# An attention loop of two tiles on TensorE, with GpSimd copying each tile's rows to a buffer of its own

## The edit

TensorE's loop over the attention covers two tiles in place of four. For each tile GpSimd copies the rows of queries (128 columns) and of keys (192 columns) of each head from the loaded pair to one of two buffers of a tile, as 32-bit words of two bf16 values; TensorE reads these. A load of rows waits for GpSimd's copies in place of TensorE's scores and stands before the load of `x_tile` in the queue. The mask has five kinds in place of three, so that its place can be computed from the pair. Several later buffers share the memory of the new ones.

```diff
-        mask = sb("mask", [P, 3 * BLOCKS * WIN], BF16)
+        mask = sb("mask", [P, 5 * BLOCKS * WIN], BF16)
...
-        early = sb("early", [P, 4 * EXPERTS])
+        early = sb("early", [P, PART // 2])
...
-        q_rows, k_rows = ([flat.rearrange("p (h t) -> p h t", h=HEADS) for flat in flats] for flats in (q_flat, k_flat))
+        q_pairs, k_pairs = ([flat[0:ROWS, 0:PART // 2].rearrange("p (h t) -> p h t", h=HEADS) for flat in flats]
+                            for flats in ((early, hid_flat), (xT, prod_flat)))
+        TILE_KEYS = P + 2 * W
+        tile_rows = sb("tile_rows", [P, HEADS * (P + TILE_KEYS)])
+        own_rows = [tile_rows[:, p * HEADS * P // 2:(p + 1) * HEADS * P // 2] for p in range(2)]
+        key_rows = [tile_rows[:, HEADS * P + p * HEADS * TILE_KEYS // 2:HEADS * P + (p + 1) * HEADS * TILE_KEYS // 2]
+                    for p in range(2)]
+        q_words, k_words = ([v[0:ROWS].rearrange("p (h t) -> p h t", h=HEADS) for v in rows] for rows in (own_rows, key_rows))
+        q_rows, k_rows = ([v.bitcast(BF16)[0:ROWS].rearrange("p (h t) -> p h t", h=HEADS) for v in rows]
+                          for rows in (own_rows, key_rows))
...
+                if i + 1 < PAIRS:
+                    sp.wait_ge(rows_ready, 4 * i)
+                    rows(i + 1)
                 x_load(2 * i, 0)
-                if i + 1 < PAIRS:
-                    sp.wait_ge(scores_done, 2 * GROUPS * i)
-                    rows(i + 1)
                 x_load(2 * i + 1, 1)
...
-            def b1_operands(i, first, last):
-                for p in range(2):
-                    t = 2 * i + p
-                    mid_values(t, p)
+            def copy_rows(t, j, k):
+
+                p, u = k % 2, k // 2
+                if p == 0:
+                    pool.wait_ge(rows_in[u], 64 * (j + 1))
+                need(pool, scores_done, GROUPS * (t - 1))
+                hold(pool)
+                at = p * (P // 2)
+                nc.gpsimd.tensor_copy(q_words[p], q_pairs[u][:, :, at + W // 2:at + W // 2 + P // 2]).then_inc(rows_ready, 1)
+                nc.gpsimd.tensor_copy(k_words[p], k_pairs[u][:, :, at:at + TILE_KEYS // 2]).then_inc(rows_ready, 1)
+
+            def b1_operands(j, first, last):
+                for k in range(4):
+                    t, i, p = 4 * j + k, 2 * j + k // 2, k % 2
                     edge_values(t + 1, i + p, 1 - p)
+                    if not (last and k > 0):
+                        copy_rows(t + 3, j + (k + 3) // 4, (k + 3) % 4)
+                    if not (last and k == 3):
+                        mid_values(t + 1, 1 - p)
+            copy_rows(0, 0, 0)
+            copy_rows(1, 0, 1)
             edge_values(0, 0, 0)
-            over_pairs(pool, PAIRS, b1_operands)
+            mid_values(0, 0)
+            copy_rows(2, 0, 2)
+            over_pairs(pool, NQ, b1_operands)
...
-            def scores(t, j, k, half):
+            def scores(t, i, p, half):
...
-                p, u = k % 2, k // 2
-                kind = j % 2 if k == 0 else 1 + j % 2 if k == 3 else 1
-                mask_at = bass.ds(kind * (BLOCKS * WIN), BLOCKS * WIN)
+                mask_at = bass.ds((i % 4 + p) * (BLOCKS * WIN), BLOCKS * WIN)
                 if half == 0:
-                    pe.wait_ge(rows_in[u], 64 * (j + 1))
+                    pe.wait_ge(rows_ready, 2 * (t + 1))
...
-                                                  q_rows[u][:, 4 * g + h, p * P + (b + 1) * W:p * P + (b + 2) * W],
-                                                  k_rows[u][:, 4 * g + h, p * P + b * W:p * P + b * W + WIN],
+                                                  q_rows[p][:, 4 * g + h, b * W:(b + 1) * W],
+                                                  k_rows[p][:, 4 * g + h, b * W:b * W + WIN],
...
-            def b1_pe(j, first, last):
-                for k in range(4):
-                    t, p = 4 * j + k, k % 2
-                    following = (t + 1, j + k // 3, (k + 1) % 4)
-                    more = not (last and k == 3)
+            def b1_pe(i, first, last):
+                for p in range(2):
+                    t = 2 * i + p
+                    following = (t + 1, i + p, 1 - p)
+                    more = not (last and p == 1)
...
-            over_pairs(pe, NQ, b1_pe)
+            over_pairs(pe, PAIRS, b1_pe)
```

More of the change, by code:

```diff
@@ L149, in attention_and_product_keys @@
         x1T = hid_flat[:, 2048:2560]
-        r2 = sb("r2", [P, 4, P])
-        y2 = sb("y2", [P, 4, P])
+        r2 = tile_rows[:, 0:512].rearrange("p (a d) -> p a d", a=4)
+        y2 = tile_rows[:, 512:1024].rearrange("p (a d) -> p a d", a=4)
         x3 = two("x3", [P, 4, P + 1])
@@ L174, in attention_and_product_keys @@
         q_shift = sb("q_shift", [P, PH])
-        keys_scaled = sb("keys_scaled", [P, PH, KEYS])
-        keys_shifted = sb("keys_shifted", [P, PH, KEYS])
-        w_sim = sb("w_sim", [P, PH * KEYS])
+        keys_scaled = tile_rows[:, 1024:1536].rearrange("p (a k) -> p a k", a=PH)
+        keys_shifted = tile_rows[:, 1536:2048].rearrange("p (a k) -> p a k", a=PH)
+        w_sim = tile_rows[:, 2048:2560]
         c_rows = sb("c_rows", [P, PH * KEYS], BF16)
@@ L191, in attention_and_product_keys @@
         limits = two("limits", [P, PK_HEADS, 10])
-        rel_exp = two("rel_exp", [P, PH, KEYS])
+        rel_exp = [tile_rows[:, 2560 + 512 * p:3072 + 512 * p].rearrange("p (a k) -> p a k", a=PH) for p in range(2)]
         def halves(flat):
@@ L229, in attention_and_product_keys @@
         rows_in = two_sems("rows_in")
+        rows_ready = sem("rows_ready")
         x_in = two_sems("x_in")
@@ L760, in b1_pe @@
                     values(t, p, 0)
-                    if not (first and k == 0):
+                    if not (first and p == 0):
                         attn_out(t - 1, 1 - p, GROUPS * t + 3)
@@ L846, in similarities @@
                 need(pe, masked, 2 * (t - 1))
-                nc.tensor.matmul(ps[:, p, :], xT_tile[p][:], w_sim[:], start=True, stop=False, skip_group_check=True)
+                nc.tensor.matmul(ps[:, p, :], xT_tile[p][:], w_sim, start=True, stop=False, skip_group_check=True)
                 nc.tensor.matmul(ps[:, p, :], row_heads[:], c_rows[:], start=False, stop=True, skip_group_check=True
@@ L1006, in rel_exps @@
                 need(a, left_ready, t - 1)
-                nc.scalar.activation(rel_exp[p][:].rearrange("p a k -> p (a k)"), ps[:, p, :], ACT.Exp
+                nc.scalar.activation(rel_exp[p].rearrange("p a k -> p (a k)"), ps[:, p, :], ACT.Exp
                                      ).then_inc(relexp_done, 1)
@@ L1016, in _ @@
             a.wait_ge(w_sim_done, 1)
-            copy(w_sim[:], ps[:, 6, :]).then_inc(w_sim_copied, 1)
+            copy(w_sim, ps[:, 6, :]).then_inc(w_sim_copied, 1)
             a.preload_act_table_set(TABLES)
@@ L1054, in _ @@
             m = mask[:].rearrange("p (b c) -> p b c", c=WIN)
-            V.tensor_copy(m, bcast(ps[:, 2, 0:WIN], 1, 3 * BLOCKS)).then_inc(mask_ready, 1)
+            V.tensor_copy(m, bcast(ps[:, 2, 0:WIN], 1, 5 * BLOCKS)).then_inc(mask_ready, 1)
             v.wait_ge(mask_ready, 1)
             V.memset(m[:, 0, 0:W], MASKED).then_inc(mask_ready, 1)
-            V.memset(m[:, 3 * BLOCKS - 1, 2 * W:WIN], MASKED).then_inc(mask_ready, 1)
+            V.memset(m[:, 5 * BLOCKS - 1, 2 * W:WIN], MASKED).then_inc(mask_ready, 1)
             def shift(t, p, half):
@@ L1133, in ln1_apply @@
                 v.wait_ge(ln_step, 2 * n + 1)
-                V.tensor_tensor(y2[:], y2[:], bcast(ln1_g_all[:], 1, 4), ALU.mult).then_inc(ln_step, 1)
+                V.tensor_tensor(y2, y2, bcast(ln1_g_all[:], 1, 4), ALU.mult).then_inc(ln_step, 1)
                 v.wait_ge(ln_step, 2 * n + 2)
@@ L1137, in ln1_apply @@
                 need(v, x1T_done, n - 1)
-                V.tensor_tensor(x1[q], y2[:], bcast(ln1_b_all[:], 1, 4), ALU.add).then_inc(x1_done, 1)
+                V.tensor_tensor(x1[q], y2, bcast(ln1_b_all[:], 1, 4), ALU.add).then_inc(x1_done, 1)
             def ln2_stats(n, q):
@@ L1142, in ln2_stats @@
                 v.wait_ge(x1b2_done, n + 1)
-                V.tensor_tensor(r2[:], ps[:, 3, :].rearrange("p (a d) -> p a d", a=4), x1_b2[q][:], ALU.add
+                V.tensor_tensor(r2, ps[:, 3, :].rearrange("p (a d) -> p a d", a=4), x1_b2[q][:], ALU.add
                                 ).then_inc(r2_done, 1)
@@ L1151, in ln2_apply @@
                 v.wait_ge(r2_normed, n + 1)
-                V.tensor_tensor(r2[:], r2[:], bcast(ln2_g_all[:], 1, 4), ALU.mult).then_inc(r2_scaled, 1)
+                V.tensor_tensor(r2, r2, bcast(ln2_g_all[:], 1, 4), ALU.mult).then_inc(r2_scaled, 1)
                 v.wait_ge(r2_scaled, n + 1)
@@ L1155, in ln2_apply @@
                 need(v, x3_done, n)
-                V.tensor_tensor(r3, r2[:], x_lnb[q][:], ALU.add).then_inc(r3_done, 1)
+                V.tensor_tensor(r3, r2, x_lnb[q][:], ALU.add).then_inc(r3_done, 1)
             def ln3_stats(n):
@@ L1258, in split_constants @@
```

(2 more changed lines are left out.)

## What the kernel has to compute

```python
def _sliding_attn(q, k, v, w):                    # q = k = v = src split into heads, w = 32
    qc = q.reshape(B, Hh, nc, w, d)               # blocks of 32 queries
    kc = kp[:, :, idx, :]                         # for each block its 96 keys: one window back, one on
    vc = vp[:, :, idx, :]
    scores = jnp.einsum('bhcqd,bhckd->bhcqk', qc, kc)
    valid = (jnp.abs(rel) <= w) & (k_pos >= 0) & (k_pos < S)
    p = jax.nn.softmax(jnp.where(valid[None, None], scores, jnp.float32(-1000000000.0)), axis=-1)
    return jnp.einsum('bhcqk,bhckd->bhcqd', p, vc)

def _L0_attn_ref(src, ...):
    x = _layernorm(src + attn, ln1_g, ln1_b)
    ff = jnp.maximum(x @ W1 + b1, 0.0) @ W2 + b2
    return _layernorm(x + ff, ln2_g, ln2_b)

x = _layernorm(x + _L0_attn_ref(x, ...))
x = _layernorm(x + _L0_ffn_ref(x, ...))           # the product-key layer
```

## Baseline

| | before |
|---|---|
| time, median of 3 runs | 853.34 us |
| the profiled execution: its time | 846.28 us |
| the profiled execution: its span | 844.4 us |
| TensorE matmul busy | 568.5 us (67%) |
| VectorE busy | 592.4 us (70%) |
| ScalarE busy | 351.6 us (42%) |
| GpSimd busy | 381.5 us (45%) |
| granted TensorE clock, mean | 0.864 of full speed |
| moved by DMA | 65.72 MB |
| attention, from the first scores to the last | 27 to 343 us |

### Profiler output for the unedited kernel

How to read it: one execution, slowest core, us unless ns; L and a number is a source line. 1 busy time by engine, 2 the same in 40 slices (tenths; PEclk the granted TensorE clock), 3 DMA queues, 4 the chain that set the end, 5 groups by cost and what they waited for, 6 DMA issues and landing times.

```text
span 844.4 us, 42026 instructions
## 1 busy us (share of the span) xinstructions
PE 568.5 (67%) x17769; PEld 476.6 (56%) x17799; DVE 592.4 (70%) x1860; ACT 351.6 (42%) x549; POOL 381.5 (45%) x559
## 2 busy tenths in 40 slices
PE   0656547565566467778784557778777777777775
PEld 0455546555555356545553437667667666667665
DVE  6544535444444255669997678979999999999983
ACT  4333414343323234435553242444544454555441
POOL 7000000000000000235564157868888888888982
PEclk9977868877767688889997667989999999999998
DMA  6684545354635242100000012212232322222221
GB/s 205 160 218 116 139 126 121 79 120 104 179 73 123 71 104 51 45 13 14 25 13 1 7 34 57 66 40 63 65 71 62 73 63 62 62 62 65 63 61 37
DMA packets 45630, 65.72 MB, mean 78 GB/s; under 512 B 5712, under 2 KB 37712, under 8 KB 42960
## 3 DMA queue, kind: packets, MB, share of 16 engines
q1 hardware_dynamic: 45520, 64.04, 30.5%
HBM read 36.49 MB, written 8.65 MB: 53 GB/s over the span
## 4 chain that ended last, share of the span: by engine, by line
PE 34%; DVE 34%; issue 26%; DMA 2%; POOL 2%; DVEq 1%; SPq 1%; another core or an unknown queue 1%; ACT 1%; POOLq 0%; ACTq 0%
PE ps L719 9%; PE ps L734 6%; DVE top L1286 5%; PE ps L699 4%; DVE wq_sb L1317 4%; PE ps L709 3%; PE ps L862 3%; DVE prod L1341 3%; PE ps L883 3%; DVE r L1123 3%; DVE hid L1332 2%; DVE best L1297 2%; DVE stats L1103 2%; DVE r_x L1326 2%; PE ps L871 2%
## 5 line engine op out<-in xcount | busy, mean ns | idle before, releaser
L904 ACT ACTIVATE arena<-ps 128x512 f32<-128x512 f32 x128 | 71.6, 595 | 199.6 <-PE ps L719 199.3
L523 POOL COPY v_mid<-x_tile 128x128 f32<-128x128 f32 x32 | 10.4, 325 | 223.5 <-DVE kept L1089 223.1
L883 PE MATMUL ps<-up_sb,prod 128*128 128x128 f32 x512 | 79.7, 318 | 46.8 <-DVE prod L1341 46.5
L883 PEld LDWEIGHTS ps<-up_sb,prod 128*128 128x128 f32 x512 | 73.5, 225 | 53.1 <-DVE prod L1341 53.1
L862 PE MATMUL ps<-arena,hid 128*32 128x32 f32 x8192 | 82.3, 201 | 25.6 <-issue 21.7
L1067 DVE TENSOR_REDUCE row_max<-ps 128x8 f32<-128x768 f32 x64 | 61.1, 955 | 54.5 <-PE ps L709 54.5
L862 PEld LDWEIGHTS ps<-arena,hid 128*32 128x32 f32 x8192 | 77.4, 113 | 30.9 <-issue 23.2
L734 PE MATMUL ps<-v_mid,arena 128*32 128x9 f32 x2048 | 47.0, 185 | 62.2 <-issue 62.2
L719 PE MATMUL ps<-ident,arena 128*128 128x128 f32 x512 | 84.3, 319 | 3.2 <-issue 2.8
L734 PE MATMUL ps<-v_edge,arena 128*32 128x9 f32 x2048 | 57.2, 187 | 34.5 <-issue 34.4
L632 POOL TENSOR_TENSOR wq_sb<-wq_sb,rel_exp 128x1024 f32<-128x1024 f32 x32 | 76.2, 2381 | 8.5 <-POOL rel_exp L628 7.2
(11 more groups left out here) (155 smaller groups left out, 1292.6 us busy)
## 6 DMA issues: line engine op xcount, KB each, us to landing
arena<-r_x SPq DMA_DIRECT2D x128, 128.0 KB, 2.4
early<-terms SPq DMA_DIRECT2D x16, 360.0 KB
xT<-terms SPq DMA_DIRECT2D x16, 360.0 KB
hid<-terms SPq DMA_DIRECT2D x16, 360.0 KB
prod<-terms SPq DMA_DIRECT2D x16, 360.0 KB
x_tile<-in_x_wrapped SPq DMA_DIRECT2D x32, 128.0 KB, 7.0
x<-in_x SPq DMA_DIRECT2D x8, 256.0 KB, 2.8
xT_tile<-xT SPq DMA_DIRECT2D x32, 64.0 KB, 1.9
```

Of the source, the lines that this page charges most:

```text
L883: mm = nc.tensor.matmul(ps[:, 6 + p, 0:P], pairs[:, c // 2, c % 2], up_sb[:, c, :], start=False, stop=(c == EC - 1))
L904: return nc.scalar.activation(out_ap, in_ap, ACT.Copy)
```

## Expected

TensorE's own issue was taken to bound the attention: 198 us for 32 tiles plus 12 us of fetching, about 213 us with first copies in place of 316, so about 100 us less: 755 us, range 728 to 790.

## Timing with the edit

Faster: a run takes 12.6% less time than it did.

The kernel after the change took 745.9 us (median of four runs, 741.06 to 750.94) where the kernel before took 853.13 us beside it (852.88 to 854.66). The ratio is 0.874, with a 95% interval of 0.8673 to 0.8808. The profiled execution took 743.06 us, its span is 741.3 us.

The account below looks back on a forecast made before the run.

Parts of the forecast that it names:

- Idle time on issue is instruction fetching: TensorE's attention weight loads: about 135 us idle on issue for 32 tiles, 4.2 us of a tile's 9.9, read as instruction fetching.
- A body of about 1,200 records stays, one of 2,000 does not: TensorE loop bodies: the last stage's 1,200 records seem to stay, the attention's 2,000 not; the new body has about 1,000.
- The pace of a tile: Attention loop: 5.3 us for nearly a whole tile without its pause, VectorE 4.9 us; with waits 6.2 us per tile.
- What fetching is left: Attention: the first and last pairs and the loop's first pass must still be fetched, 12 us more.
- The copies: GpSimd in the attention: an estimated 2.7 us per tile, fitting into a tile and delaying only the first scores, by 3 us.
- The sum: Attention: about 213 us with the first copies in place of 316; later stages unchanged, about 100 us fall away.
- The rival at 858 us: Attention pauses are a cost per instruction or of busy DMA queues and stay; copies add time; chance of slower 0.04.
- waits for the loads of rows: Attention loop: row loads come due every 12.5 us; waits for them are included in the 6.2 us per tile.

## Review

### Why the prediction was right

The main cause of the 107 us is that TensorE's loop body became short enough to stay on the engine. With everything else of the change kept and the loop put back to four tiles, the kernel took 848.9 us against 854.3 us of the kernel before and 745.9 us of the kernel after. With the old kernel kept, four tiles per pass and no copies, but half of the value matmuls merged so that a body has 26% fewer records, it took 745.1 us; the same merging in the kernel after took it from 745.9 to 733.2 us, so that only some 13 us are the merging's own. So it is the size of the body, neither the number of tiles in it nor the buffers, that decides.

- *Idle time on issue is instruction fetching.* The prediction read this from 22 instruction packets in a stretch of 100 us of the attention against 2 in 140 us of the last stage. In the main it holds: after the change the whole attention moved 9 packets in place of 65, and none between 85 and 230 us. Over the 65, the 134.7 us of weight-load idle time on issue are about 2 us a packet. But the prediction took all of that label for fetching, and a part of it is something else: 54.4 us of such waits are left between the first and the last scores, 30.8 us of them from 84 to 230 us, where no packet landed from 85 us on. An estimate of the body's size from rows: from 150 to 250 us the kernel before moved 0.36 MB and ran 2,313 matmul records, that is 9.5 tiles of 244, so 38 KB a tile, some 152 KB for four tiles and 76 KB for two, and 112 KB for four tiles with 26% fewer records. The Trainium skill ("Runtime: NRT & Kernel Launch", section "Instruction fetch mechanics") gives TensorE 128 KiB for instructions, refilled in blocks of 16 KiB. Both agree with the rows: 0.36 MB in 22 packets is 16.4 KB each, the body estimated at 152 KB was fetched in each pass and those of 112 and 76 KB were not. The same section says that a taken branch stalls for a fetch when its target isn't in a window of two such blocks, and that "there's no instruction cache that benefits from spatial locality". The trace differs, and it decides: a loop of two tiles, by the estimate more than four blocks long, ran for 145 us without one packet, so a body that fits was not fetched again.
- *A body of about 1,200 records stays, one of 2,000 does not.* Four tiles of 488 records of matmuls and weight loads (1,952) were fetched in each pass; four tiles of 360 (1,440) and two of 488 (976) were not. The edge lies between 1,440 and 1,952 records, and wasn't narrowed further.
- *The pace of a tile.* Predicted were 6.2 us on average with 5.3 us where nothing waits. From 85 to 230 us the kernel after ran 5,601 matmul records at 244 a tile, that is 23.0 tiles or 6.3 us each. The stretch with the fewest waits, from 207.5 to 229.6 us, ran four tiles at 5.5 us.
- *What fetching is left* was put at 12 us for the first and last pairs and the first pass. It was not priced apart. The first 58 us of the attention (27 to 85 us) ran 1,326 records, 5.4 tiles, and so took 24 us more than the pace of 6.2 us gives, with eight instruction packets in them and a pause of 6.3 us at 68.3 us; how much of the 24 us is fetching stays open.
- *The copies* were put at 2.7 us a tile and free but for 3 us at the start. They took 2.51 us a tile. The first scores came 0.5 us later (27.4 in place of 26.9 us), not 3 us, as in the profiled execution the rows ahead of the first copies had landed about 2 us earlier. With the copies left out from the third tile on the kernel took 743.8 us, within its spread of the 745.9 us with them.
- *The sum*: 213 us for the attention, and the later stages unchanged. Measured were 213.6 us from 27.4 to 241.0 us and 500.3 us behind it (500.8 before). That the two meet so closely is in part luck. The sum counted 32 tiles where the stretch to the last scores holds 30.5, about 9 us too many at its pace, and it held 3 us of first copies, which stand ahead of that stretch; the start of the attention was put some 12 us too low. The profiled executions, 846.28 and 743.06 us, lie 103 us apart, which is what the sum gives; the prediction rounded it to 100. The median of 745.9 us is 9 us under the predicted 755 us, and the runs of the kernel after spread over 10 us themselves.
- *The rival at 858 us* had the pauses stay, as a cost per instruction or of the busy DMA queues. The kernel after issues the same matmuls and weight loads, so a cost of each would have stayed; and the DMA share from 27 us to the last scores rose from 0.47 to 0.63 while the pauses went. Both are out. Its time is near what the change gives with TensorE's loop over four tiles, 848.9 us, but there the fetching makes it.

One step lay in the sum without being named: TensorE's clock. In the attention with its pauses the granted clock was 0.78, and 0.76 from 100 to 200 us in the run with the loop put back to four tiles; without them it was 0.90, and the same 7,431 matmul records were busy 22.6 us less. The chain of the kernel after shows both levels: eight transposes stand 1.71 us at 167.97 us (1.2 GHz), behind a pause that ended at 164.65 us, and 0.87 us at 170.50 us (2.4 GHz). The prediction had this inside its pace per tile, which was read from a stretch at full clock.

What bounds the loop now is in part a load. Between 84 and 230 us GpSimd waited nine times, 38.0 us in all, for `x_tile` to land (median 6.6 us from issue, at most 12.3). TensorE's seven remaining pauses of over 1 us (1.3 to 4.1 us, 17.5 us in all) each end 0.1 us after GpSimd has copied `v_edge` behind such a wait. The prediction had named waits for the loads of rows in their place. That loads of rows ahead of it in the queue make `x_tile` late is likely, and wasn't tried.

### What to carry to other kernels

When an engine's idle time ends on "issue" and no other engine or DMA is named, look at the instruction queue by stretches: packets that keep coming while a loop runs say that its body is fetched again in each pass. The label alone says less: with the packets gone, pauses of up to 4.1 us still ended on "issue", and they were waits for a copy whose data had landed late. Count the records of a body and compare with a loop of the same kernel that moves no packets; shortening the body below that, even at the price of copies on an idle engine, can be worth a third of the stage. Fewer instructions are not less time by themselves: small matmuls merged into wide ones ended the fetching too, and still the kernel took 816 us, against 745 us where the merged ones stayed narrow.

### What the runs showed of the hardware that was not expected

Value matmuls of float32 with 32 columns of weights, put at four different places of the columns in turn, stood 0.012 us per record in the chain at full clock (56 records, 0.66 us). With 128 columns of weights and the same 9 columns of data each record stood 0.13 us (6 records, 0.77 us). One wide matmul in place of four narrow ones thus took nearly three times as long as the four, and the kernel with three quarters of its value matmuls so merged went from 745.9 to 820.5 us, with one packet of instructions from 100 to 200 us and TensorE busy all of that time. In the Trainium skill ("TensorE: Matmul & The Clock Gate", section "Why this matters for your kernels") small matmuls whose outputs start at different multiples of 32 partitions each take a group of columns of their own and run at once. These rows agree with that as far as it goes: four at once account for a factor of four at most, and between 0.012 and 0.13 us lies a factor of eleven. The wide weight loads are longer too (median 192 ns against 109 to 113 ns); the rest stays open.
